# The softmax sum in the attention denominator: from a VectorE instruction to identity products on TensorE

### Which function is being tuned?

```python
RENORM_EPS = 1e-05
scores = jnp.einsum('bhqd,bhkd->bhqk', qh, kh)
probs = jax.nn.softmax(scores, axis=-1)
rank = jnp.argsort(jnp.argsort(-attention_weight, axis=-1), axis=-1)
probs = probs * (rank < TOP_K).astype(probs.dtype)
probs = probs / (jnp.sum(probs, axis=-1, keepdims=True) + RENORM_EPS)
out = jnp.einsum('bhqk,bhkd->bhqd', probs, vh)
```

### Which lines change?

The extra columns of v hold 1 / RENORM_EPS in place of 1, and an identity product per half of the heads adds Z to those columns in the same accumulation. Column DH of `o_ps` is then (K + 1e-5 Z) / 1e-5. VectorE's reciprocal reads it from PSUM; the instruction that formed the denominator and its buffer go, and the scaling by 1 / RENORM_EPS is a constant of the instruction that scales the output.

```diff
@@ sbuf
-        den = sb("den", [P, H])
@@ gpsimd, once
-                pool.memset(vrem[SLOT * j:SLOT * j + REM, :, :, j, DH:VW], 1.0).then_inc(pool_step, 1)
+                pool.memset(vrem[SLOT * j:SLOT * j + REM, :, :, j, DH:VW], 1.0 / RENORM_EPS).then_inc(pool_step, 1)
-            pool.memset(vmain[:, :, :, DH:VW], 1.0).then_inc(pool_const, 1)
+            pool.memset(vmain[:, :, :, DH:VW], 1.0 / RENORM_EPS).then_inc(pool_const, 1)
@@ tensor, attend(t, g)
                 pe.matmul(o_ps[:, HG * g:HG * g + HG].rearrange("p h d -> p (h d)"), exT[:, g, HG], vr,
                           start=True, stop=False)
+                pe.matmul(o_ps[:, HG * g:HG * g + HG, DH], ident[:], zsum[:, t % 2, HG * g:HG * g + HG],
+                          start=False, stop=False)
@@ vector, attention_out(t)
-                v = t % 2
                 dve.wait_ge(o_done, t + 1)
-                a = step(dve.scalar_tensor_tensor(out=den[:], in0=zsum[:, v], scalar=RENORM_EPS, in1=o_ps[:, :, DH],
-                                                  op0=ALU.mult, op1=ALU.add))
-                dve.wait_ge(dve_step, a)
-                a = step(dve.reciprocal(rden[:], den[:]))
+                a = step(dve.reciprocal(rden[:], o_ps[:, :, DH]))
                 dve.wait_ge(dve_step, a)
                 since(dve, att3_done, min(t, LAST - 1))
-                dve.scalar_tensor_tensor(out=att[:].rearrange("p (h d) -> p h d", h=H), in0=o_ps[:, :, 0:DH], scalar=1.0,
+                dve.scalar_tensor_tensor(out=att[:].rearrange("p (h d) -> p h d", h=H), in0=o_ps[:, :, 0:DH], scalar=1.0 / RENORM_EPS,
```

### What did one profiled run look like?

How to read it: one execution, slowest core, us unless ns; L and a number is a source line. 1 busy time by engine, 2 the same in 40 slices (tenths; PEclk the granted TensorE clock), 3 DMA queues, 4 the chain that set the end, 5 groups by cost and what they waited for, 6 DMA issues and landing times.

```text
span 375.2 us, 8738 instructions
## 1 busy us (share of the span) xinstructions
PE 319.6 (85%) x2505; PEld 280.5 (75%) x2505; DVE 341.4 (91%) x1719; ACT 281.4 (75%) x692; POOL 268.6 (72%) x528
## 2 busy tenths in 40 slices
PE   7598878599898989898998998998989898699864
PEld 6497767488787878787787877877878786598853
DVE  4999989869999999999999999999999999956861
ACT  3875869658889797979798897979798979521761
POOL 7287367276978778787888887878788786745730
PEclk9889599999999999999999999999999999957985
DMA  7872202002020203030201102020202000000010
GB/s 212 223 223 67 69 0 69 1 0 71 2 68 3 68 1 83 3 81 3 61 24 25 59 17 68 16 70 16 70 6 77 2 16 1 3 14 16 2 42 29
DMA packets 26750, 17.60 MB, mean 47 GB/s; under 512 B 3608, under 2 KB 26700, under 8 KB 26703
## 3 DMA queue, kind: packets, MB, share of 16 engines
q1 hardware_dynamic: 26703, 17.05, 16.4%
HBM read 14.95 MB, written 2.10 MB: 45 GB/s over the span
## 4 chain that ended last, share of the span: by engine, by line
DVE 61%; ACT 11%; POOL 10%; PE 9%; issue 7%; DMA 1%; SPq 1%; DVEq 0%; ACTq 0%; POOLq 0%
DVE wk L1297 28%; DVE top L1291 21%; DVE negmax L1281 4%; DVE amax L1361 4%; ACT ex L1003 2%; PE ps_a L761 2%; POOL ex L440 1%; POOL rstd L420 1%; PE ps_o L797 1%; PE ps_o L724 1%; ACT kbd L946 1%; POOL diag L527 1%; ACT wtern L968 1%; DVE amax L1356 1%; DMA ctx_rem<-in_ctx_dram 1%
## 5 line engine op out<-in xcount | busy, mean ns | idle before, releaser
L1297 DVE MATCH_REPLACE8 wk<-top,wk 128x154 f32<-128x154 f32 x384 | 111.3, 304 | 0.0
L1291 DVE MAX8 top<-wk 128x8 f32<-128x154 f32 x384 | 88.9, 305 | 0.0
L761 PEld LDWEIGHTS ps_a<-diag,hid 128*128 128x128 f32 x648 | 79.3, 197 | 0.9
L761 PE MATMUL ps_a<-diag,hid 128*128 128x128 f32 x648 | 79.5, 280 | 0.0
L1003 ACT ACTIVATE ex<-ps_s,negmax 128x154 f32<-128x154 f32 x128 | 47.5, 385 | 1.7 <-DVE negmax L1281 1.7
L687 PE MATMUL ps_s<-kbd,qT 128*128 128x308 f32 x128 | 41.5, 448 | 6.3 <-ACT ex L1003 4.1
L646 PE MATMUL ps_o<-ident 128*128 128x128 f32 x318 | 42.5, 285 | 2.7 <-ACT kbd L946 2.7
L646 PEld LDWEIGHTS ps_o<-ident 128*128 128x128 f32 x318 | 40.1, 201 | 3.3 <-issue 2.7
L1297 DVE MATCH_REPLACE8 wk<-top,wt 128x154 f32<-128x154 f32 x128 | 37.1, 303 | 0.0
L704 PE MATMUL ps_b<-ident,ex 128*128 128x128 f32 x124 | 19.4, 279 | 19.8 <-issue 8.3
L440 POOL TENSOR_TENSOR ex<-ex,keep 128x512 f32<-128x512 f32 x30 | 34.9, 1163 | 0.0
(11 more groups left out here) (181 smaller groups left out, 748.8 us busy)
## 6 DMA issues: line engine op xcount, KB each, us to landing
wt<-in_fside_Bx8xSxS_dram SPq DMA_DIRECT2D x15, 616.0 KB, 4.3
out_dram<-res SPq DMA_DIRECT2D x16, 128.0 KB, 1.7
xs<-in_x_dram SPq DMA_DIRECT2D x1, 1536.0 KB, 9.6
hid<-in_L_ffn_w_dram SPq DMA_DIRECT2D x1, 1024.0 KB, 8.3
hid<-in_L_ffn_w_dram SPq DMA_DIRECT2D x2, 512.0 KB, 9.2
wt<-in_fside_Bx8xSxS_dram SPq DMA_DIRECT2D x4, 154.0 KB, 3.2
xs<-in_x_dram SPq DMA_DIRECT2D x2, 256.0 KB, 4.1
ctx_main<-in_ctx_dram SPq DMA_DIRECT2D x1, 256.0 KB
```

What stands on the lines that cost most here:

```text
L761: mm = pe.matmul(y[:, c * P:c * P + P], hid[:, c, col + k:col + k + P], diag[:, c, k], start=False, stop=(k == 2 and c == 4 * n + 3))
L1291: step(dve.max(top8[:, h], src[:, u, h]))
L1297: ins = dve.match_replace(wk[:, u, h], top8[:, h], src[:, u, h], KNOCKED)
```

### How long did it take before?

| | |
|---|---|
| median of 3 runs | 376.57 us (375.01 to 377.1) |
| the profiled execution | 377.03 us, its span 375.2 us |
| VectorE busy | 341.4 us (91% of the span) |
| TensorE matmuls busy | 319.6 us (85%) |
| ScalarE busy | 281.4 us (75%) |
| GpSimd busy | 268.6 us (72%) |

### What happened to the run time?

Faster: a run takes 0.69% less time than it did.

The changed kernel takes 374.71 us (median of 22 executions, 371.63 to 377.3) against 377.25 us for the kernel before (22 executions, 374.05 to 379.17). The ratio is 0.9931, with a 95% interval of 0.9903 to 0.9959: 2.6 us less (1.5 to 3.7). The ratio leaves out the changed kernel's slowest execution, 377.3 us, which ran at a lower granted TensorE clock than the others.

The account below looks back on a forecast made before the run. The prediction took VectorE to bound the kernel where the change acts: 14 tiles x 0.18 us = 2.5 us less, 1.2 us more at the end, so 376.57 - 1.3 = 375.3 us, 8 times in 10 between 373.4 and 376.9 us.

Parts of the forecast that it names:

- VectorE bounds the kernel in 14 tiles, 0.18 us each, 2.5 us: Normalisation in each tile: VectorE runs without a wait, so dropping the denominator's instruction saves 0.18 us a tile, 2.5 us over 14.
- The reciprocal reads PSUM for nothing: VectorE's reciprocal: no price for a PSUM source, since the small tensor_scalar takes 149 ns from PSUM or SBUF.
- The products vanish in TensorE's slack in the middle: Middle tiles: the identity products, about 0.24 us a half or 0.5 us a tile, are absorbed by 1.8 us of slack.
- The strongest way to a longer time: the later scores reach VectorE's row maximum in every tile: Every tile: query turn and scores behind the products delay VectorE's row maximum, costing 4.3 us, 380.9 us; no separate chance given.
- The products cost 1.2 us at the end: Last two tiles: the chain runs through the value products, so identity products add 2 x 0.20 + 2 x 0.39 = 1.2 us.
- 2 x 0.39 us for the last tile: End of the kernel: the part of the 1.2 us priced at a lower clock, from value products taking 1.55 us per four.
- The sum, 1.3 us less: Whole kernel: 2.5 us less on VectorE, 1.2 us more at the end, 376.57 - 1.3 = 375.3 us.
- faster by over 0.5%: Whole kernel's time: the outcome class of a gain above 0.5%, given 0.30.
- the likelier one: Whole kernel's time: the outcome class of a change within 0.5%, given 0.63.

### Why was the prediction right, and where its sum was off?

**The main cause.** The kernel became faster because VectorE, which works without a pause through the middle of the kernel, lost one instruction per tile: the step, the distance between the starts of VectorE's scaled attention outputs of two successive tiles, fell from 19.89 to 19.70 us in both traces of the changed kernel. With the instruction put back and the identity products kept, the step was 19.90 us again and the time 1.0023 of the kernel before (0.9993 to 1.0052), where the changed kernel had 0.9931 (0.9903 to 0.9959) and, timed again, 0.9943 (0.9914 to 0.9973). With the products left out and the instruction gone, the step was 19.70 us and the time 0.9954 (0.9923 to 0.9985).

**VectorE bounds the kernel in 14 tiles, 0.18 us each, 2.5 us.** Right in its mechanism and in the 0.18 us (0.19 was measured), but not in the 14. The prediction read one middle tile and took the first ones to be like it. In the first two distances VectorE waits for ScalarE, 1.4 and 5.6 us in the kernel before, and the distance to the third output was 24.5 to 24.6 us with and without the instruction. 12 distances show the gain, from the third output to the last but one: 236.01 us before, 233.70 us changed, 12 x 0.19 = 2.3 us.

**The reciprocal reads PSUM for nothing.** Right: it took 199 ns from PSUM and 203 ns from SBUF. The Trainium skill's page "Perfetto Trace Analysis", section "Optimizing Scalar/DVE Operations", gives VectorE an access overhead of about 60 ns on SBUF and 125 ns on PSUM per instruction; this trace doesn't show that difference, and the measurement decides.

**The products vanish in TensorE's slack in the middle.** Right: with the products but VectorE's old work, the step was 19.90 us against 19.89.

**The strongest way to a longer time: the later scores reach VectorE's row maximum in every tile.** That did not happen. (Its 380.9 us were reckoned with 0.4 us of products a tile, where the forecast itself has 0.5.) In the changed kernel's first trace VectorE waited 0.4 us in all for the scores, at the start of the kernel; a trace without the identity products has 0.9 us of such a wait, and the kernel before in its second trace 0.3 us, so it isn't theirs.

**The products cost 1.2 us at the end.** That they lie on the path there is right, and their size is the least certain term. With the products of the last two tiles made fourfold, the ratio rose from 0.9931 and 0.9943 to 0.9998, or 0.17 to 0.21 us for each added pair, which makes 0.7 to 0.8 us for the four pairs of the change; the interval of that is 0.1 to 1.2 us, so the forecast is at its edge. Two traces whose granted clock is alike in the end have it 0.8 us longer in the changed kernel (50.93 against 50.13 us, from the scaled output of the last tile but one to the end of the span). With VectorE's instruction put back, the products made the kernel 0.9 us slower (-0.3 to 2.0). Leaving them out of the changed kernel did not make it faster (373.84 against 373.22 us), but that comparison is uncertain by 1.6 us. The forecast took 2 x 0.39 us for the last tile from a trace in which the granted clock there was 0.50. The kernel before has 1.00 at the same place in another execution: a clock read from one trace was taken for a property of the kernel.

**The sum, 1.3 us less.** With the measured terms it is 2.3 - 0.8 = 1.5 us less. Both terms were forecast too large, and the errors nearly cancel. The two measurements say 2.6 us (1.5 to 3.7) and 2.1 us (0.0057 x 375.97; 1.0 to 3.2), so 1.5 us is at the lower edge of the first interval and inside the second. What the remaining 0.6 to 1.1 us are, if they are anything, stays open. The time came out closer than the gain, and that is luck: 375.3 us was reckoned from 376.57 us, the median of 3 executions, where 22 gave 377.25. The gain of 0.69% lies in the class "faster by over 0.5%", which had been given 0.30, not in the likelier one.

**A rival that fell as the main cause.** In the first traces the end, from the scaled output of the last tile but one, was 4.3 us shorter in the changed kernel, with GpSimd and VectorE meeting in another order and TensorE's clock higher. Traced again, the kernel before had 50.13 us there and the changed kernel 50.93, so those 4.3 us belong to the two executions. Two things remain that could hold a part of the 0.6 to 1.1 us, and neither is shown to: where the granted clock falls, which alone moves the end by about 2.5 us between executions of one kernel (its mean over the timed executions gives no hint, 0.951 for the changed kernel, 0.949 and 0.952 in two groups of the kernel before), and the order at the last tile, where VectorE's first mask starts 0.6 us behind GpSimd's rescaling in both traces of the kernel before and 0.03 and 1.19 us ahead of it in the two of the changed kernel.

### What carries over to other kernels?

Where one engine works without a pause, a small instruction taken from it is worth its start-to-start distance (0.19 us for one of 0.15 us) times the tiles in which that engine does not wait, here 12 of 16; count them in the trace, the first ones too. Work moved to an engine with 1.8 us of slack per tile is free there, and shows at the end, where the roles change. Before a term is priced in the end of a kernel, look at whether its clock is the same in a second execution. And two traces that differ by 5.3 us where the medians differ by 2.5 us are to be compared stage by stage, with the steps of the steady stage first.

### What did the runs show of the hardware that had not been expected?

- Some of VectorE's instructions are held up while GpSimd rescales its tile: 1.86 us in place of 0.25 us in the kernel before, 2.83 in place of 0.69 us and 2.58 in place of 0.47 us in the two traces of the changed kernel. All three read two operands from SBUF. VectorE's MAX8, which reads one, took 0.29 to 0.33 us each time in every trace, inside such a rescaling too. The Trainium skill's page "SBUF — State Buffer", section "Who interferes with whom", says that a VectorE instruction with two SBUF inputs contends with a GpSimd instruction that reads SBUF; these traces agree, with a hold of about 1.6 to 2.1 us.
- Two executions of the same kernel before have TensorE's weight loads idle for 3.25 us (its matmuls for 3.09) at the same place ahead of the last tile; in one the granted clock then is 0.50 (1.2 GHz) from 330 us on, in the other 1.00 (2.4 GHz). The idle time alone did not decide it.
- A pair of products with 4 columns costs about as much as one with 33: eight instructions, four pairs, of the first took 0.95 us in the kernel with fourfold products, eight of the second 0.97 us in the kernel before. Between these two widths the moving columns didn't set the time.
